# Perceiver layer on eight cores: self-attention keys masked for four heads, score products on 64 rows into two banks, new engine orders

## The edit

Keys are masked for 4 heads instead of 8: the mask `headm` has 4 columns, a head's column serves channels of both 64-row parts, and a masked tile is 128x512 instead of 128x1024. A score step now issues, for each sequence, two products over 64 rows each (rows 0 to 63 and 64 to 127) of 128 columns, one into each of two banks; SC0 and SC1 fill both banks together, and VectorE starts on either only after SC1. The heads come out in another order, so the values of PV are picked in that order and the rows of W_proj and the value bias are loaded in it, by 1 and 2 more DMAs. All four orders are new: in TensorE's there are 28 Z steps instead of 11, nine of them in a row between VR.0 and PT1.0, and the one before OM.1 is gone.

```diff
--- before.py
+++ after.py
@@ -69,31 +69,32 @@
 PE_ORDER = (
-    "O VA XT0 O O O XT1 D0 O O O J0 J2 J1 LF D1 CT:0 H0 VB CT:1 H1 G0 H2 S0:0 S1:0 I0 G1 CT:2 S2:0 S3:0 I1 P0:0 S0:1 S1:1 "
-    "CT:3 S2:1 P1:0 S3:1 I2 S0:2 S1:2 P0:1 S2:2 AC:0 S3:2 P1:1 CT:4 S0:3 S1:3 P0:2 LV AC:1 S2:3 P1:2 F0 S3:3 S0:4 CT:5 S1:4 "
-    "S2:4 P0:3 S3:4 AC:2 P1:3 LP:0 S0:5 S1:5 CT:6 F1 P0:4 S2:5 AC:3 P1:4 S3:5 S0:6 LP:1 S1:6 S2:6 CT:7 F2 P0:5 AC:4 S3:6 "
-    "S0:7 P1:5 LP:2 S1:7 OM.0 LP:3 S2:7 P0:6 AC:5 P1:6 S3:7 LP:4 OT0.0 P0:7 OT1.0 LP:5 AC:6 P1:7 WO.0 LP:6 AC:7 LP:7 Z OM.1 "
-    "OT0.1 T0.0 T1.0 OT1.1 KT1.0 QT.0 KT0.0 WO.1 SC0.0 VR.0 Z SC1.0 Z PT0.0 PT1.0 T0.1 T1.1 PV.0 KT0.1 QT.1 KT1.1 T4.0 VR.1 "
+    "O XT0 VA O O O XT1 D0 O O O LF J0 J2 J1 D1 CT:0 H0 H1 VB CT:1 G0 H2 S0:0 S1:0 I0 G1 CT:2 S2:0 S3:0 I1 P0:0 S0:1 S1:1 "
+    "O XT0 VA O O O XT1 D0 O O O LF J0 J2 J1 D1 CT:0 H0 H1 VB CT:1 G0 H2 S0:0 S1:0 I0 G1 CT:2 S2:0 S3:0 I1 P0:0 S0:1 S1:1 "
+    "CT:3 S2:1 P1:0 S3:1 I2 S0:2 S1:2 S2:2 P0:1 AC:0 S3:2 P1:1 S0:3 S1:3 CT:4 P0:2 LV AC:1 S2:3 P1:2 F0 S3:3 S0:4 CT:5 S1:4 "
+    "S2:4 P0:3 S3:4 AC:2 P1:3 S0:5 S1:5 LP:0 F1 S2:5 P0:4 CT:6 AC:3 S3:5 P1:4 LP:1 S0:6 F2 S1:6 CT:7 S2:6 P0:5 AC:4 S3:6 "
+    "LP:2 P1:5 S0:7 OM.0 S1:7 LP:3 S2:7 P0:6 AC:5 LP:4 P1:6 OT0.0 S3:7 OT1.0 LP:5 P0:7 AC:6 P1:7 LP:6 WO.0 AC:7 LP:7 OM.1 "
+    "OT0.1 T0.0 T1.0 OT1.1 QT.0 KT0.0 KT1.0 WO.1 SC0.0 SC1.0 Z VR.0 Z Z Z Z Z Z Z Z Z PT1.0 PT0.0 Z T0.1 T1.1 PV.0 Z KT0.1 "
+    "QT.1 KT1.1 VR.1 T4.0 SC0.1 SC1.1 Z Z PJ.0 Z Z PT0.1 PT1.1 Z Z PV.1 Z Z Z T4.1 Z Z Z PJ.1 Z T3.0 Z Z FK.0 Z FR.0 T3.1 "
+    "FV.0 FK.1 FR.1 FV.1").split()
 ...
@@ -142,7 +143,7 @@
         ident = sb("ident", [P, P])
         mbias = sb("mbias", [P, NK])
         poison = sb("poison", [P, 2])
-        headm = sb("headm", [P, 8])
+        headm = sb("headm", [P, 4])
 
 
         left_h, left_l = sb("left_h", [P, 2, NB], F32R), sb("left_l", [P, 2, NB], F32R)
@@ -193,8 +194,8 @@
         ffn_in = [x1, hn, hT]
 
         scratch = [kM[:], wq[:].rearrange("p k n -> p (k n)")]
-        keys_masked = [t.rearrange("p (c h t) -> p c h t", c=2, h=8) for t in scratch]
-        p2T = [t[:, 0:512].rearrange("p (c q) -> p c q", c=4) for t in scratch]
+        keys_masked = [t[:, 0:1024].rearrange("p (c h t) -> p c h t", c=2, h=4) for t in scratch]
+        p2T = [t[:, 1024:1536].rearrange("p (c q) -> p c q", c=4) for t in scratch]
         kr = [t[:, 512:768].rearrange("p (k t) -> p k t", k=2) for t in scratch]
         ka = [t[:, 768:1024].rearrange("p (k t) -> p k t", k=2) for t in scratch]
         gate = [sc[:, a].rearrange("p h k -> p (h k)")[:, 0:DM] for a in range(2)]
@@ -297,7 +298,7 @@
-        N_VALUES, N_WEIGHTS, N_FFN, N_SMALL, N_LAST = 3, 5, 3, 5, 2 * NT
+        N_VALUES, N_WEIGHTS, N_FFN, N_SMALL, N_LAST = 3, 6, 3, 7, 2 * NT
         N_CTX_DMA, CONSTS = 2, 5
 
         @block.sync
@@ -330,7 +331,9 @@
                 sp.dma_start(ffn_in[n][:], w.rearrange("(k p) c -> p k c", p=P)).then_inc(ffn_staged, 16)
             sp.dma_start(wo[:], Wo.rearrange("(k p) n -> p k n", p=P)).then_inc(weights_in, 16)
             sp.dma_start(wqkv[:], Wqkv.rearrange("(k p) n -> p k n", p=P)).then_inc(weights_in, 16)
-            sp.dma_start(wproj[:], Wproj.rearrange("(k p) n -> p k n", p=P)).then_inc(weights_in, 16)
+            quads = Wproj.rearrange("(c g p) n -> c p g n", g=2, p=64)
+            for c in range(2):
+                sp.dma_start(wproj[c * 64:(c + 1) * 64], quads[c]).then_inc(weights_in, 16)
             sp.dma_start(bo_row[:], bo.partition_broadcast(P)).then_inc(weights_in, 16)
             sp.dma_start(bp_row[:], bproj.partition_broadcast(P)).then_inc(weights_in, 16)
             sp.dma_start(xb[:], x_rows).then_inc(xres_in, 16)
@@ -658,10 +661,16 @@
                                                  vw[:, :, r, :], start=(k == 0 and b == 0), stop=(k == 1), skip_group_check=True)
                 elif name in ("SC0", "SC1"):
                     c = int(name[2])
+                    both = bank_of("SC0", a), bank_of("SC1", a)
+                    if c == 0:
+                        for before in same_bank_before("SC1", a):
+                            pe.wait_ge(*copied(*before))
                     for b in range(HB):
                         at = (HB * a + b) * NQ
-                        last = pe.matmul(bank[b * NQ:(b + 1) * NQ, 0:256], q2T[:, c, at:at + NQ],
-                                         keys_masked[a][:, c, :, b * NQ:(b + 1) * NQ], start=True, stop=True)
+                        for g in range(2):
+                            rows = slice(g * 64, g * 64 + 64)
+                            last = pe.matmul(both[g][b * NQ:(b + 1) * NQ, c * P:(c + 1) * P], q2T[rows, c, at:at + NQ],
+                                             keys_masked[a][rows, c, :, b * NQ:(b + 1) * NQ], start=True, stop=True)
                 elif name in ("PT0", "PT1"):
                     n = int(name[2])
                     pe.wait_ge(sexp_done, SEXP_NTH[f"E{n}", a])
@@ -674,7 +683,7 @@
                             pe.wait_ge(*copied("PT1", a))
                         for b in range(HB):
                             last = pe.matmul(bank[b * NQ:(b + 1) * NQ, c * 64:(c + 1) * 64], p2T[a][:, c, b * NQ:(b + 1) * NQ],
-                                             vb[:, b, c].rearrange("p r d -> p (r d)"), start=True, stop=True)
+                                             vb[:, b, 2 * (c % 2) + c // 2].rearrange("p r d -> p (r d)"), start=True, stop=True)
                 elif name == "PJ":
                     for k in range(2):
                         last = pe.matmul(bank[:, 0:DM], cvT[:, k, part], wproj[:, k, :], start=(k == 0), stop=(k == 1))
@@ -904,7 +913,10 @@
                 act.dma_start(mraw[r * NQ:(r + 1) * NQ, :], mask[0, 0, :, :]).then_inc(mask_in, 16)
             for n, v in enumerate((g2, be2, mur, muk)):
                 act.dma_start(vec_rest[2 * n:2 * n + 2, :], v.rearrange("(k p) -> k p", p=P)).then_inc(small_in, 16)
-            act.dma_start(vec_rest[8:14, :], bqkv.rearrange("(k p) -> k p", p=P)).then_inc(small_in, 16)
+            act.dma_start(vec_rest[8:12, :], bqkv[0:2 * DM].rearrange("(k p) -> k p", p=P)).then_inc(small_in, 16)
+            quads = bqkv[2 * DM:3 * DM].rearrange("(c g p) -> c g p", g=2, p=64)
+            for c in range(2):
+                act.dma_start(vec_rest[12:14, c * 64:(c + 1) * 64], quads[c]).then_inc(small_in, 16)
             act.wait_ge(ident_made, 2)
             act.activation(table_warm[:], ident[:, 0:2], ACT.Copy)
             for name, of in steps(ACT_ORDER):
@@ -1010,7 +1022,7 @@
 
             def constants():
                 dve.wait_ge(ident_made, 2)
-                dve.tensor_reduce(headm[:], ident[:].rearrange("p (h d) -> p h d", d=SD), AX.X, ALU.add).then_inc(consts_made, 1)
+                dve.tensor_reduce(headm[:], ident[:].rearrange("p (g h d) -> p h g d", g=2, d=SD), AX.XY, ALU.add).then_inc(consts_made, 1)
                 dve.wait_ge(mask_in, 16 * P // NQ)
                 dve.tensor_reduce(poison[:, 1:2], mraw[:], AX.X, ALU.max).then_inc(consts_made, 1)
                 dve.tensor_scalar(mbias[:], mraw[:], -MASKED, MASKED, ALU.mult, ALU.add).then_inc(consts_made, 1)
@@ -1061,7 +1073,7 @@
                                 own).then_inc(aux_free, 1)
 
             def closing(name, a):
-                dve.wait_ge(post_full, CLOSING_NTH[name, a])
+                dve.wait_ge(post_full, CLOSING_NTH["SC1" if name == "SC0" else name, a])
                 part, bank = token_part(a), bank_of(name, a)
                 if name == "OT1":
                     last = dve.tensor_copy(qT[:, 4:8, part], bank[:].rearrange("p (n t) -> p n t", n=4))
@@ -1075,8 +1087,8 @@
                 elif name in ("KT0", "KT1"):
 
                     c = int(name[2])
-                    last = dve.scalar_tensor_tensor(out=keys_masked[a][:, c], in0=bank[:, 0:TP].unsqueeze(1).broadcast_to([P, 8, TP]),
-                                                    scalar=bcol[:, 2 + c:3 + c], in1=headm[:].unsqueeze(2).broadcast_to([P, 8, TP]),
+                    last = dve.scalar_tensor_tensor(out=keys_masked[a][:, c], in0=bank[:, 0:TP].unsqueeze(1).broadcast_to([P, 4, TP]),
+                                                    scalar=bcol[:, 2 + c:3 + c], in1=headm[:].unsqueeze(2).broadcast_to([P, 4, TP]),
                                                     op0=ALU.add, op1=ALU.mult)
                 elif name in ("SC0", "SC1"):
                     eight = slice(8 * int(name[2]), 8 * int(name[2]) + 8)
```

More of the change, by code:

```diff
@@ L71 @@
 PE_ORDER = (
[5 rows of a table removed]
-    "SC0.1 Z SC1.1 PJ.0 Z Z PT0.1 Z PT1.1 PV.1 T4.1 Z PJ.1 T3.0 Z Z FK.0 Z FR.0 T3.1 FV.0 FK.1 FR.1 FV.1").split()
-ACT_ORDER = (
[5 rows of a table removed]
[6 rows of a table added]
+    "FV.0 FK.1 FR.1 FV.1").split()
+ACT_ORDER = (
[5 rows of a table added]
     "E0.1 E1.1 PT0.1 PT1.1 T4.1 T3.0 XM.0 FK.0 T3.1 FR.0 XM.1 FK.1 FR.1").split()
 DVE_ORDER = (
[7 rows of a table removed]
```

(6 more changed lines are left out.)

## The computation

```python
x = x + xattn(layernorm(x), ctx_768, ..., mask)          # 16 heads of 64, keys 257, context width 192
x = x + attn(layernorm(x), ...)
x = x + ffn(layernorm(x), ...)

def _L0_attn_ref(x, ln_gamma, ln_beta, W_qkv, b_qkv, W_proj, b_proj):
    h, dh = (16, 16)                                      # x: (64, 32, 256)
    ...
    qkv = x_n @ W_qkv + b_qkv
    q, k, v = jnp.split(qkv, 3, axis=-1)
    ...
    scores = jnp.einsum('bhqd,bhkd->bhqk', q, k) * SCALE
    scores = scores - jnp.max(scores, axis=-1, keepdims=True)
    attn = jnp.exp(scores)
    attn = attn / jnp.maximum(jnp.sum(attn, axis=-1, keepdims=True), 1e-12)
    ctx = jnp.einsum('bhqk,bhkd->bhqd', attn, v)
    return ctx @ W_proj + b_proj
```

## Baseline

| | before |
|---|---|
| median of 3 runs (lowest to highest) | 132.33 us (131.19 to 134.98) |
| the profiled execution's own time | 132.33 us |
| its span, slowest core (core 0) | 130.3 us |
| spans of the eight cores | 127.3 to 130.3 us |
| TensorE busy | 121.0 us (93%) |
| VectorE busy | 84.9 us (65%) |
| ScalarE busy | 83.2 us (64%) |
| GpSimd busy | 49.2 us (38%) |
| TensorE's share of the chain that ended last | 82% |

### Its profile

How to read it: one execution, slowest core, us unless ns; L and a number is a source line. 1 busy time by engine, 2 the same in 40 slices (tenths; PEclk the granted TensorE clock), 3 DMA queues, 4 the chain that set the end, 5 groups by cost and what they waited for, 6 DMA issues and landing times.

```text
span 130.3 us, 3150 instructions; the slowest of 8 cores (127.3 to 130.3 us)
## 1 busy us (share of the span) xinstructions
PE 121.0 (93%) x1138; PEld 103.7 (80%) x1138; DVE 84.9 (65%) x268; ACT 83.2 (64%) x222; POOL 49.2 (38%) x91
## 2 busy tenths in 40 slices
PE   5998799999999999999999999998999789959990
PEld 5987778899898689887989987887897379748870
DVE  5632529999976635687655947168593786787642
ACT  0090369999999979999989979543210823733420
POOL 6300100005795748799538965792002000000000
PEclk9999999999999999999999999999999977999999
DMA  3899891188966000303000000000000000000011
GB/s 77 215 184 287 218 284 45 23 239 191 317 243 206 2 4 6 83 5 80 3 0 5 3 0 0 0 5 0 0 0 5 0 0 5 0 0 5 0 40 40
DMA packets 9538, 9.19 MB, mean 70 GB/s; under 512 B 2938, under 2 KB 8116, under 8 KB 9524
## 3 DMA queue, kind: packets, MB, share of 16 engines
q1 hardware_dynamic: 9232, 8.95, 25.1%
q10 hardware_dynamic: 228, 0.04, 0.2%
q0 software_dynamic: 64, 0.01, 0.0%
HBM read 8.70 MB, written 0.26 MB: 69 GB/s over the span
## 4 chain that ended last, share of the span: by engine, by line
PE 82%; DMA 8%; DVE 3%; SPq 2%; ACT 1%; issue 1%
PE score L523 15%; DMA wq<-in_L_xattn_Wq 8%; PE probT L534 6%; PE probT L442 3%; PE ac_main L553 3%; PE ac_main L548 3%; PE score L592 3%; PE aux L502 3%; PE ac_tail L550 3%; PE ac_main L549 3%; PE ac_tail L554 3%; PE ac_tail L632 3%; PE post L632 3%; PE pre L484 2%; PE probT L703 2%; PE score L442 2%
## 5 line engine op out<-in xcount | busy, mean ns | idle before, releaser
L369 POOL TENSOR_SCALAR pr<-pr,rsum,poison 128x257 f32<-128x257 f32 x32 | 19.0, 604 | 20.6 <-DVE rsum L1049 20.6
L379 POOL TENSOR_TENSOR prT_l<-prT,prT_h 128x512 fp32r<-128x512 f32 x16 | 20.5, 1283 | 7.1 <-ACT prT_h L835 6.9
L1043 DVE CUSTOM_DVE_ANT_0 sm<-score,mbias 128x257 f32<-128x257 f32 x32 | 13.3, 419 | 9.3 <-PE score L523 6.8
L821 ACT ACTIVATE pr<-sm,nmx 128x257 f32<-128x257 f32 x32 | 16.2, 509 | 0.4
L835 ACT ACTIVATE prT_h<-prT 128x512 fp32r<-128x512 f32 x16 | 10.0, 628 | 2.4 <-PE ac_tail L554 2.4
L523 PE MATMUL score<-cT_h,qk_h 128*128 128x258 f32 x32 | 10.7, 334 | 0.0
L534 PE MATMUL probT<-ident,pr 128*128 128x128 f32 x64 | 9.8, 276 | 0.0
L827 ACT ACTIVATE prT<-probT 128x512 f32<-128x512 f32 x16 | 9.6, 599 | 0.1
L523 PE MATMUL score<-cT_h,qk_t 128*128 128x258 f32 x32 | 9.1, 284 | 0.0
L523 PE MATMUL score<-cT_h,qk_l 128*128 128x258 f32 x32 | 9.1, 283 | 0.0
L523 PE MATMUL score<-cT_l,qk_h 128*128 128x258 f32 x32 | 9.0, 282 | 0.0
(11 more groups left out here) (289 smaller groups left out, 338.7 us busy)
## 6 DMA issues: line engine op xcount, KB each, us to landing
cx_in<-in_ctx SPq DMA_DIRECT2D x8, 192.0 KB, 5.0
wq<-in_L_xattn_Wq SPq DMA_DIRECT2D x2, 512.0 KB, 7.9
wo<-in_L_xattn_Wo SPq DMA_DIRECT2D x1, 1024.0 KB, 9.6
wqkv<-in_L_attn_W_qkv SPq DMA_DIRECT2D x1, 768.0 KB, 9.0
acm<-in_L_xattn_Wkv SPq DMA_DIRECT2D x2, 256.0 KB, 8.5
cx_in<-in_ctx SPq DMA_DIRECT2D x8, 64.0 KB, 5.4
wvn<-in_L_xattn_Wkv SPq DMA_DIRECT2D x1, 512.0 KB, 5.1
wvt<-in_L_xattn_Wkv SPq DMA_DIRECT2D x2, 256.0 KB, 6.0
```

The source lines that it names most:

```text
L369: last = pool.tensor_scalar(p, p, rsum[:, j % 2, t:t + 1], poison[:, 0:1], ALU.mult, ALU.mult)
L379: pool.tensor_tensor(prT_l[:, :, cut], prT[:, :, cut], prT_h[:, :, cut], ALU.subtract).then_inc(prob_lower, 1)
L821: act.activation(pr[j % 2][:, t, :], sm[:, t % 2, :], ACT.Exp, bias=nmx[:, j % 2, t:t + 1], scale=-1.0, accum_out=ssum[:, j % 2, t:t + 1]) ...
L1043: dve.tensor_tensor_reduce(sm[:, t % 2, :], score[t % 2][:, 0:NK], mbias[:], DH ** -0.5, BIG, ALU.add, ALU.min, nmx[:, j % 2, t:t + 1]).th ...
```

## Forecast, written ahead of the run

After the loop, core 0 was taken as bound by a chain from layer norm to softmax. Gains of 1.7 + 0.4 + 0.1 + 0.1 - 0.3 = 2.0 us gave a 128.3 us span and 130.3 us time, range 128.6 to 132.2 us.

## Measured

Change in run time: +2.6%.

The changed kernel took 135.96 us in the median of 12 executions (134.8 to 137.6), the kernel before 132.61 us beside it (12 executions). Some executions of either kernel are some per cent longer with a lower clock on one group of cores, and ratios leave those out: 1.0265, 95% interval 1.0206 to 1.0323. It is slower. On three other chips the kernel before had medians of 134.64, 133.78 and 133.05 us, and the changed kernel, run again on the second of them, took 135.75 us there with a ratio of 1.0139 (1.0047 to 1.0231). The seven executions of the kernel before on the first of them lie between 130.70 and 149.34 us, so lowest times stand beside the medians there.

A forecast was written before the change was run, and what follows sets the result against it.

The forecast's parts named there:

- The new orders in the loop: In the loop over the sequences: reordered steps gain 0.1 us, since TensorE is already nearly full there.
- Nine added Z steps: After the loop on core 0: they fill TensorE's hole before the second half's transposes; clock holds at 1.00, 1.7 us less.
- The halved key masks and score products: Second half's scores after the loop: shorter last masked tile gains about 0.4 us, halved score products 0.1 us.
- Z steps overrun by 0.3 us: Before the second half's transposes: nine Z steps take about 2.2 us, most fit the hole, perhaps 0.3 us lost.
- The core without a clock drop: Core 6, at 128.2 us: gains only the small terms, about 0.3 us, and does not hold the kernel back.
- 2.0 us between span and time: Whole kernel: the difference core 0 showed, added to its forecast span of about 128.3 us to give 130.3 us.
- The strongest way to the other side: In the tail: added Z steps overrun their holes at every link and the clock still falls later; about 133.3 us.

## Afterwards

### Why the prediction was wrong

The forecast was 130.3 us, 2.0 us less than before; measured were 135.96 us, 3.35 us more. **The main cause is the new step orders in the loop over the sequences: they made TensorE wait for normalised probabilities, and the stretch from the first score product to the second half's output products grew from 66.6 to 68.3 us on every core, with the same 66.3 to 66.4 us of TensorE work.** That is 1.7 of the 3.35 us. With the orders of before from the start to the end of the loop and everything else changed, the stretch was back at 66.6 us; that kernel took 133.15 us (at best 131.58 us) beside 134.64 us (at best 130.70 us) of the kernel before. Four single steps put back gave 1.4 of the 1.7 us of the stretch, but no clear gain in the time. The rest of the 3.35 us is 0.6 us behind the loop on a core at full clock, 0.7 us more between the longest span and the time, and late starts of the slowest cores; against it stands a tail that no longer loses its clock.

Point by point:

- *The new orders in the loop were counted as 0.1 us gained, "since TensorE is already nearly full there".* This step failed. A TensorE that is nearly full has nothing to gain from a new order and much to lose: its idle time went from 0.4 to 2.0 us. The place of each step was in the diff. GpSimd's subtraction stood before the normalisation that TensorE needed next (0.35 us), the score products that had covered a wait came after it (0.56 us), and VectorE's reciprocals came behind a copy split (0.45 us).
- *Nine added Z steps (products that nobody reads) fill a hole of TensorE and hold the clock, worth 1.7 us.* The traces bear this out: with the changed kernel's orders TensorE was busy 4.86 of 5.15 us before the transposes of the second half's normalised tokens, and every core stayed at 1.00 after it. At unchanged orders the lost clock had cost 10.49 - 8.86 = 1.63 us from these transposes to the end of the second half's attention, near the 1.7 us; the stage at full clock got 0.38 us longer, so such a core gained 10.49 - 9.24 = 1.25 us. In the profiled execution before, five cores of eight had kept their clock and gained nothing here. With the new form of the scores and all orders of before, all eight cores lost the clock and the stage took 11.7 to 12.1 us, so the new form does need new orders in the tail; how much of that the Z steps do and how much the score steps side by side was not run.
- *The halved key masks and score products are worth 0.4 + 0.1 us at full clock.* They halved as said (0.75 us for a mask, 0.67 us for both score steps together, where 128-row products issued back to back took 1.07 us), but the stage from the second half's transposes on, where the 0.4 us were expected, is 0.38 us longer at full clock. The masks no longer held the scores: on core 3 the last was written at 109.50 us, and TensorE came to the scores at 110.04 us, behind the values product and the transposes of the first half's attention output. Both stood ahead of the scores before as well, but the first key product, which then started 1.04 us after the second half's transposes, now starts 1.42 us after them, behind a Z step. VectorE's four passes over the scores did not shrink and began 0.66 us later. With the old masks and the new orders this stage took the same 9.25 us, so its loss comes with the orders. The form gives 0.41 us, all of it ahead of the transposes.
- *Z steps overrun by 0.3 us.* The nine did not overrun: on core 3 they ended at 104.37 us, and the layer norm that the transposes wait for at 104.55 us. But the transposes started only at 105.35 us, behind those of the first half's attention weights, which waited for their exponentials, and a further Z. So the stretch from the second half's residual add to its transposes was 0.18 us longer, net of the 0.41 us that the form gives; with the old form and the new orders it was 5.60 instead of 5.02 us, a loss of 0.6 us by the orders.
- *The core without a clock drop gains 0.3 us and does not hold the kernel back.* Such a core lost 2.3 us instead, even where its start was not late: 1.66 us in the loop, 0.6 us in the tail.
- *2.0 us between span and time.* It was 1.9 us in the median in the kernel before and in two kernels that had only the form or only the orders; in kernels with the new form and the new tail together the medians were 2.3 to 2.9 us (2.6 us for the changed kernel; single executions 1.9 to 3.1 us). These 0.7 us lie outside every core's span. They are measured and not explained.
- *The strongest way to the other side (overruns at every link of the tail and a clock that falls all the same, 133.3 us)* named the wrong place. The clock held, and the tail cost 0.6 us; the loop, which it left out, cost 1.7 us, and the time came out 2.7 us over even this figure.

What the slowest core adds: in the profiled execution after, two cores began their queries at 12.04 and 12.32 us, against 9.07 us at the latest before, since their ScalarE was still issuing small DMAs; lines of one of them, whose first two take 0.27 to 0.35 us each on the other six cores:

```profile
4.38 1.53 ACTq L915 DMA_DIRECT2D acm<-in_L_ffn_mu_r  x1
5.94 1.97 ACTq L915 DMA_DIRECT2D acm<-in_L_ffn_mu_k  x1
...
8.61 1.14 ACTq L919 DMA_DIRECT2D acm<-in_L_attn_b_qkv  x2
9.78 1.28 ACT L921 ACT_TABLE_LOAD   x1 [9.78 <-issue]
```

The two slow issues are old ones, not the added. The late start costs a second time: the clock of these two cores fell to 1.2 GHz at 11.8 and 12.0 us, just before their queries began, and from there to the first score product they took 14.5 us, where the four cores with no wait for a DMA on the way took 13.0 us. Over all profiled executions, 10 of 48 cores with seven issues in this place began their queries at 11 us or later, and 1 of 32 with five (issues of small vectors on ScalarE ahead of its table load). That the added issues make this commoner is likely and not shown: with them moved, the time did not fall, as TensorE then waited for the bias (1.9 to 4.2 us on all cores when SyncE issued it, 1.1 and 1.7 us on two cores when ScalarE issued it later) or, on the slowest core, 2.3 us for the last rows of the context. The new orders of the start were not put back alone. The slowest core's 4.0 us, from 127.79 to 131.81 us for the last residual add, are 3.3 us of start and 1.8 us of loop, less 1.0 us in the tail where the clock is back.

### What to carry to other kernels

Where an engine is over 99% busy between two points, go through each reordered step in the diff and ask which other engine's result it needs and what used to run while that result was made; one step out of its place, in the list of GpSimd, TensorE or VectorE, cost 0.35 to 0.56 us here. Judge a clock filler by how many cores lose the clock without it, and take a reordering and a filler apart before keeping both: here the loop's new orders cost 1.7 us of the loop and could be left out without giving up the clock in the tail. Compare the same stage on a core at full clock and on one below it before a clock drop is priced.

### What the runs showed of the hardware

- A VectorE subtraction of two SBUF operands (128x128) took 0.28 us alone and 1.21 us when it started 0.2 us after a two-input subtraction of GpSimd; it ended at 81.56 us, just after GpSimd's at 81.41 us. One of 128x256 took 0.42 us alone and 1.50 us in such a place. Beside GpSimd's one-input scaling it mostly kept its 0.41 us, but took 0.62 and 0.70 us at two places of the kernel before. The Trainium skill, "GPSIMD Engine Reference", 1. Specifications, says that the two engines share their SBUF interfaces, with contention for VectorE instructions that have two SBUF inputs; the trace agrees.
- 32 products of 64 rows and 32 columns each, over two row parts, four column parts and two banks, take 0.27 to 0.29 us each and 0.67 us together. The Trainium skill, "TensorE: Matmul & The Clock Gate", Part 3: Packing small matmuls — row/col tiling, says that such tiles run concurrently; the trace agrees: in groups of eight they start 6 or 7 ns apart, with 62 to 87 ns between groups.
- The same work before the same step kept the clock or lost it: with TensorE busy 3.56 of 4.98 us it fell on three of eight cores and stayed at 1.00 on five. With 3.4 to 3.7 of 5.94 us it fell on all eight, with 4.86 of 5.15 us on none. In the kernel before no single idle stretch in these 4.98 us was longer than 0.8 us.
- The same small DMA issue on ScalarE (one vector, the same line) took 0.28 us on one core and 2.26 us on another of the same execution.
